# R's first powers as single-precision products, idle products from a tile cleared by VectorE, and one GpSimd wait, in a graph network kernel on eight cores

**Profile.** The page is one execution under the profiler, slowest core; times in us unless marked ns, Lnnn a source line. Parts: engine busy times, 40 slices in busy tenths (PEclk is TensorE's granted clock), DMA queues, the critical chain, the costliest instruction groups (busy, mean ns, idle before and its releaser), DMA issues.

```text
span 166.0 us, 2436 instructions; the slowest of 8 cores (165.1 to 166.0 us)
## 1 busy us (share of the span) xinstructions
PE 158.1 (95%) x796; PEld 129.3 (78%) x796; DVE 113.2 (68%) x238; ACT 106.8 (64%) x228; POOL 65.2 (39%) x65
## 2 busy tenths in 40 slices
PE   3999999999999999999999999999999999999980
PEld 2878788888888888888676656678789899999970
DVE  2499789986759668787998999889971223211273
ACT  5568699899788888656599999814751213201152
POOL 6160966969999998973300000422210000000000
PEclk9999999999999999999999999999999999999999
DMA  7678932111216000000000000000000000000003
GB/s 87 223 166 231 295 112 63 65 63 12 96 30 176 7 0 2 0 4 0 0 0 0 0 0 0 4 2 0 0 0 4 0 0 0 0 4 0 0 24 102
DMA packets 4043, 7.36 MB, mean 44 GB/s; under 512 B 448, under 2 KB 1216, under 8 KB 3904
## 3 DMA queue, kind: packets, MB, share of 16 engines
q1 hardware_dynamic: 3888, 7.15, 16.2%
q10 hardware_dynamic: 144, 0.07, 0.1%
HBM read 6.69 MB, written 0.52 MB: 43 GB/s over the span
## 4 chain that ended last, share of the span: by engine, by line
PE 90%; DVE 6%; ACT 1%; POOL 1%; issue 1%; DVEq 0%; POOLq 0%
PE banks L1011 71%; PE banks L1185 6%; PE banks L1043 2%; PE banks L1194 2%; PE banks L1231 1%; DVE small L714 1%; PE banks L1233 1%; PE banks L1237 1%; PE banks L1090 1%; DVE st_y L987 1%; PE banks L1038 1%; PE banks L1032 1%; DVE ag_lo L759 1%; PE banks L1210 1%; ACT rs_y L664 1%
## 5 line engine op out<-in xcount | busy, mean ns | idle before, releaser
L1011 PE MATMUL banks<-Ah_hi,X_hi 128*128 128x512 f32 x56 | 21.9, 390 | 0.0
L1011 PE MATMUL banks<-Ah_lo,X_hi 128*128 128x512 f32 x56 | 21.8, 390 | 0.0
L1011 PE MATMUL banks<-Ah_hi,X_lo 128*128 128x512 f32 x56 | 21.8, 389 | 0.0
L759 DVE TENSOR_TENSOR ag_lo<-ag,ag_hi 128x512 fp32r<-128x512 f32 x15 | 18.2, 1213 | 4.6 <-ACT ag_hi L487 3.6
L364 POOL TENSOR_TENSOR X_lo<-X_ring,X_hi 128x512 fp32r<-128x512 f32 x12 | 17.5, 1455 | 7.3 <-ACT X_hi L440 7.3
L763 DVE BATCH_NORM_STATS2 st<-zT 128x6 f32<-128x512 f32 x28 | 19.0, 682 | 0.2 <-ACT zT L494 0.2
L494 ACT ACTIVATE zT<-banks 128x512 f32<-128x512 f32 x32 | 17.4, 594 | 2.5 <-DVE st L773 2.4
L578 ACT ACTIVATE zT<-zT,small 128x1024 f32<-128x1024 f32 (+1 forms) x18 | 18.5, 1085 | 0.4 <-DVE small L810 0.4
L755 DVE TENSOR_TENSOR ag<-banks,dinv_row 128x512 f32<-128x512 f32 x16 | 11.0, 687 | 8.5 <-PE banks L1011 8.2
L965 DVE TENSOR_TENSOR V_lo<-banks,V_hi 128x256 fp32r<-128x256 f32 x12 | 4.7, 423 | 15.6 <-ACT V_hi L652 15.6
L652 ACT ACTIVATE V_hi<-banks 128x256 fp32r<-128x256 f32 x12 | 4.4, 383 | 16.2 <-PE banks L1011 16.2
(11 more groups left out here) (216 smaller groups left out, 424.6 us busy)
## 6 DMA issues: line engine op xcount, KB each, us to landing
X_ring<-x SPq DMA_DIRECT2D x14, 256.0 KB, 3.3
A_T<-adj_t SPq DMA_DIRECT2D x4, 256.0 KB, 5.8
A_n<-adj SPq DMA_DIRECT2D x1, 1024.0 KB, 9.2
X_own<-x SPq DMA_DIRECT2D x2, 256.0 KB, 4.7
out<-y_out SPq DMA_DIRECT2D x3, 128.0 KB, 1.8
raw<-weights SPq DMA_DIRECT2D x1, 320.0 KB, 4.6
vec<-vectors SPq DMA_DIRECT2D x1, 73.5 KB, 2.0
out<-y_out SPq DMA_DIRECT2D x1, 64.0 KB, 1.9
```

Source lines behind the costliest of these rows:

```text
L759: dve.tensor_tensor(ag_lo[:, b % 2], ag_32[:, b % 2], ag_hi[:, b % 2].bitcast(F32), ALU.subtract).wait_op(ag_hi_ready, b + 1, GE).then_inc ...
L1011: done = pe.matmul(dst, w, m, start=begin, stop=end, skip_group_check=shared)
```

**Old kernel.**

| what | before |
|---|---|
| median of 3 runs, us | 167.84 |
| the profiled execution's own time, us | 167.64 |
| its span, slowest core, us | 166.0 |
| TensorE busy, share of the span | 95% |
| VectorE, ScalarE, GpSimd busy | 68%, 64%, 39% |
| TensorE's share of the chain that ended last | 90% |
| first idle product starts, us | 2.57 |
| dinv ready (end of L725), us | 11.77 |

**Reference program.**

```python
# x: (16, 512, 128), adj: (512, 512); every einsum in float32
A_norm = A + eye(n)
dinv   = rsqrt(A_norm.sum(0) + A_norm.sum(1) - diagonal(A_norm))
A_hat  = A_norm * dinv[:, None] * dinv[None, :]
agg    = einsum('nm,bmd->bnd', A_hat, features)
h      = relu(batchnorm(agg.reshape(-1, d) @ W1.T + b1))
out    = batchnorm(h @ W2.T + b2)                 # then x = layernorm(x + out)
# second layer, eight steps, then x = layernorm(x + h)
w_eff  = w * clip(d, 0, 1) @ w.T
h      = x @ fc_in_w.T + fc_in_b
for _ in range(8):
    f = sigmoid(alpha) * 0.5 * (adj @ h - h) + h @ w_eff - h + x0
    h = h + (1 / 8) * f
```

**Modification.**

- `wake`, the tile of zeros, is cleared by VectorE at the start, and its first 128 columns are also the stationary side of the idle products; the tile of ones goes. Five idle products stand at the start where two stood, and one more after `r_power(1)`.
- R^2, R^3 and R^4 come from one single-precision product each of unsplit tiles instead of three products of halves, and so do R^5 to R^8. VectorE only copies R^1 to R^4 out (`R_pow`). ScalarE and GpSimd make their hi and lo parts later; VectorE splits R^5 to R^8 at batch 2.
- The centred powers 1 to 4 were one group ahead of the aggregation. Now 1 and 2 are a single-precision product right after `r_power(2)`, between the first two transposed tiles, and 3 to 8 are two groups later. The last of these stands at batch 8, in a loop where before no such group stood.
- GpSimd's low part of X for batch 2 waits until VectorE has written the first low part of the aggregate. The low part of R^1 to R^4 follows it on GpSimd.

```diff
         f_32 = at("f_32", 83.5, [P, D])
         wake = at("wake", 72, [P, N], F32R)
-        ones = at("ones", 84, [P, P], F32R)
         f_hi = at("f_hi", 84.5, [P, D], F32R)
         f_lo = at("f_lo", 85, [P, D], F32R)
         center = at("center", 85.5, [P, P], F32R)
...
         def z_bank(b, f):
             return bank[2 + FH * (b % 2) + f]
-        G_PRODUCTS = (("center", 1, 5), ("weight", 0, 3), ("weight", 3, 6), ("weight", 6, 9), ("center", 5, 9))
+        G_PRODUCTS = (("center", 1, 3), ("weight", 0, 3), ("weight", 3, 6), ("weight", 6, 9), ("center", 3, 7),
+                      ("center", 7, 9))
         A_TR_BANKS = (2, 4, 1, 5)
         def g_bank(n):
-            return bank[6 + n % 2]
+            return bank[6 + n % 2] if n else bank[7]
         def o_bank(j, e):
             return wide[3 - j % 2][:, e]
...
         POWERS = ((1, 2), (2, 3), (3, 5), (5, 9))
+        R_BANKS = (bank[6], bank[7], bank[6], bank[6])
         def relu_count(j, f, to):
...
             pool.memset(ident[:], 0.0).then_inc(id_zero, 1)
             pool.affine_select(out=ident[:], in_=ident[:], compare_op=ALU.not_equal, fill=1.0, base=0,
                                pattern=[[-1, P]], channel_multiplier=1).wait_op(id_zero, 1, GE).then_inc(id_ready, 1)
-            pool.memset(ones[:].bitcast(F32), 1.0)
             pool.memset(R_lo[:, 0].bitcast(F32), 0.0)
-            pool.memset(wake[:].bitcast(F32), 0.0)
             pool.memset(eps, EPS).then_inc(consts_ready, 1)
             pool.tensor_scalar(center[:], ident[:], 1.0 / P, 1.0, ALU.subtract, ALU.mult).wait_op(id_ready, 1, GE)
...
                 added.then_inc(g_added, 1)
             for b in range(B - 2):
+                if b == 0:
+                    pool.wait_ge(agg_split, 1)
                 x_low(b + 2)
                 if b == 0:
+                    pool.tensor_tensor(R_lo[:, 1:5], R_pow[:, 1:5], R_hi[:, 1:5].bitcast(F32), ALU.subtract).wait_op(
+                        R_hi_ready, 1, GE).then_inc(R_split, 1)
                     pool.wait_ge(Ah_ready, T)
                     pool.wait_ge(c_row_ready, 1)
                     pt_scale(0)
...
             x_high(1)
             act.activation(dinv_row[:], bank[5], ACT.Copy).wait_op(dinv_row_mm, 1, GE).then_inc(dinv_row_ready, 1)
             act.activation(W1_hi[:], w1_raw, ACT.Copy).wait_op(weights_in, 16, GE).then_inc(W1_hi_ready, 1)
-            g_store(0)
+            act.activation(R_hi[:, 1:5], R_pow[:, 1:5], ACT.Copy).wait_op(R_ready, 3, GE).then_inc(R_hi_ready, 1)
             def center_weight():
...
                         z_store(b - 1, f)
                 if b == 3:
                     act.activation(W2_hi[:], w2_raw, ACT.Copy).then_inc(W2_hi_ready, 1)
-                if F_FROM <= b < F_FROM + 4:
+                if b == 3:
+                    act.wait_ge(R_split, 2)
+                    g_store(0)
+                if F_FROM <= b < F_FROM + 5:
                     g_store(b - F_FROM + 1)
                 if b in (1, 2):
                     if b == 1:
...
                 return links[0]
+            dve.memset(wake[:].bitcast(F32), 0.0).then_inc(wake_ready, 1)
             n = linked(dve.tensor_scalar(d_cl, vec[:, DV:DV + 1], 0.0, 1.0, ALU.max, ALU.min).wait_op(vec_in, 16, GE))
             constants_link = linked(dve.tensor_scalar(one_less_diag, vec[:, DG:DG + T], -1.0, 1.0, ALU.mult, ALU.add))
...
                 a, z = POWERS[k]
                 dve.wait_ge(R_mm, k + 1)
-                src = bank[6 + k % 2][:, 0:(z - a) * D].rearrange("p (m d) -> p m d", d=D)
+                src = R_BANKS[k][:, 0:(z - a) * D].rearrange("p (m d) -> p m d", d=D)
                 scale = DT if k == 0 else 1.0
-                dve.tensor_scalar(R_hi[:, a:z], src, scale, None, ALU.mult).then_inc(R_hi_ready, 1)
-                dve.scalar_tensor_tensor(out=R_lo[:, a:z], in0=src, scalar=scale, in1=R_hi[:, a:z].bitcast(F32),
-                                         op0=ALU.mult, op1=ALU.subtract).wait_op(R_hi_ready, k + 1, GE).then_inc(
-                                             R_ready, 1)
+                dve.tensor_scalar(R_pow[:, a:z], src, scale, None, ALU.mult).then_inc(R_ready, 1)
+            def split_last_powers():
+                a, z = POWERS[3]
+                src = R_BANKS[3][:, 0:(z - a) * D].rearrange("p (m d) -> p m d", d=D)
+                dve.tensor_copy(R_hi[:, a:z], src).wait_op(R_mm, 4, GE).then_inc(R_last_hi, 1)
+                dve.tensor_tensor(R_lo[:, a:z], src, R_hi[:, a:z].bitcast(F32), ALU.subtract).wait_op(
+                    R_last_hi, 1, GE).then_inc(R_split, 1)
             r_powers(0)
...
                 if b == 1:
                     split_f()
                 if b == 2:
-                    r_powers(3)
+                    split_last_powers()
                 if b == PN_FROM - 1:
                     add_diagonal(0, Pn_32_blocks, Pn_scaled, Pn_32_ready)
                 if b == PT_FROM - 1:
...
             def r_power(k):
-                dst = bank[6 + k % 2]
+                dst = R_BANKS[k]
                 if k == 0:
                     pe.matmul(dst[:, 0:D], wTd[:], wT, start=True, stop=True).wait_op(
                         wTd_ready, 1, GE).then_inc(R_mm, 1)
                     return
                 a, z = 1, POWERS[k][1] - POWERS[k][0] + 1
                 left = POWERS[k][0] - 1
-                split_mm(dst[:, 0:(z - a) * D], R_hi[:, left], R_lo[:, left],
-                         R_hi[:, a:z].rearrange("p m d -> p (m d)"), R_lo[:, a:z].rearrange("p m d -> p (m d)"),
-                         True, True, hi=(R_ready, k)).then_inc(R_mm, 1)
+                pe.matmul(dst[:, 0:(z - a) * D], R_pow[:, left], R_pow[:, a:z].rearrange("p m d -> p (m d)"), start=True,
+                          stop=True).wait_op(R_ready, k, GE).then_inc(R_mm, 1)
             def spread(dst, values):
...
             def wake_clock(products):
                 for _ in range(products):
-                    pe.matmul(bank[0], ones[:], wake[:], start=True, stop=True)
+                    pe.matmul(bank[0], wake[:, 0:P], wake[:], start=True, stop=True)
             def aggregate_first_two():
...
             def g_mul(n):
                 kind, a, z = G_PRODUCTS[n]
-                if n >= 2:
-
-                    pe.wait_ge(F_evac, n - 1)
-                pe.wait_ge(R_ready, len(POWERS) if n else 3)
                 dst = g_bank(n)[:, 0:(z - a) * D]
+                if n == 0:
+                    pe.wait_ge(center_ready, 1)
+                    pe.matmul(dst, R_pow[:, 0], R_pow[:, a:z].rearrange("p m d -> p (m d)"), start=True,
+                              stop=True).then_inc(F_mm, 1)
+                    return
+                pe.wait_ge(F_evac, max(n - 1, 1))
+                pe.wait_ge(R_split, 2)
                 r_hi, r_lo = (r[:, a:z].rearrange("p m d -> p (m d)") for r in (R_hi, R_lo))
                 if kind == "center":
-                    pe.wait_ge(center_ready, 1)
                     pe.matmul(dst, center[:], r_hi, start=True, stop=False)
                     pe.matmul(dst, center[:], r_lo, start=False, stop=True).then_inc(F_mm, 1)
                 else:
...
                     last = pe.transpose(dst[:, u * P:(u + 1) * P], src[:, u * P:(u + 1) * P], ident[:])
                 last.then_inc(A_tr, 1)
-            pe.wait_ge(consts_ready, 1)
-            wake_clock(2)
+            pe.wait_ge(wake_ready, 1)
+            wake_clock(5)
             r_power(0)
             wake_clock(1)
+            pe.wait_ge(id_ready, 1)
             pe.wait_ge(c_ready, 1)
             spread(bank[3], c_n).then_inc(c_row_mm, 1)
             r_power(1)
+            wake_clock(1)
             for t in range(T):
                 pe.wait_ge(adj_t_in[t], 16)
                 transposed(bank[A_TR_BANKS[t]], A_T[:, t])
                 if t == 0:
                     r_power(2)
+                    g_mul(0)
                 elif t < T - 1:
                     wake_clock(1)
             r_power(3)
-            g_mul(0)
             pe.wait_ge(dinv_ready, 1)
             spread(bank[5], dinv).then_inc(dinv_row_mm, 1)
             aggregate_first_two()
...
                     pe.wait_ge(dinv_row_ready, 1)
                 hidden(b - 1)
-                if F_FROM <= b < F_FROM + 4:
+                if F_FROM <= b < F_FROM + 5:
                     g_mul(b - F_FROM + 1)
             hidden(B - 1)
```

More of the change, by code:

```diff
@@ L196, in gnn_core @@
         out_sent = sem("out_sent")
-        id_zero, id_ready, consts_ready, center_ready = (sem(n) for n in (
-            "id_zero", "id_ready", "consts_ready", "center_ready"))
+        wake_ready, id_zero, id_ready, consts_ready, center_ready = (sem(n) for n in (
+            "wake_ready", "id_zero", "id_ready", "consts_ready", "center_ready"))
         dve_link = sem("dve_link")
@@ L215, in gnn_core @@
         P2_1_hi_ready, P2_1_ready = sem("P2_1_hi_ready"), sem("P2_1_ready")
```

(4 more changed lines are left out.)

**Estimate beforehand.** TensorE, 95% busy, was taken to bound the kernel, with VectorE's chain ahead of aggregation. Savings of 0.7 and 0.3 us less losses of 0.25 and 0.15 us gave 0.6 us less: 167.2 us, between 166.3 and 168.4 us.

**After the run.** The kernel now needs 1.1% more time.

The kernel after the change took 169.53 us (median of 4 runs, 169.37 to 169.58), the kernel before 167.84 us on the same chip. The ratio is 1.0112, with a 95% interval of 1.0099 to 1.0126: slower by 1.1%. The prediction was 167.2 us, and the measured time lies above its range.

The account below looks back on a forecast made before the run.

Parts of the forecast that it names:

- Sum: 0.7 + 0.3 - 0.25 - 0.15: Whole kernel: savings at the start and at batch 0, less added loop products and a late batch 3; 0.6 us less.
- The start: Ahead of aggregation: idle products begin about 1.1 us earlier, the clock rises sooner, row sums follow the tiles; about 0.7 us saved.
- The two single-precision products: Ahead of aggregation: the three powers' products, 0.93 us, become two of about 0.45 us each at the higher clock level.
- The clock before the second tile: At the start: TensorE reaches its higher level before the second tile's transposes, since idle products begin earlier and leave fewer holes.
- GpSimd held back: Batch 0: VectorE's low part halves, about 0.3 us of TensorE's wait gone; batch 3's low part perhaps 0.15 us late.
- Two more products in the batch loop: Batch loop on TensorE: two added products of 256 columns cost about 0.25 us.
- The strongest way to the other side: At the start: clock rises no earlier, single-precision products take about 0.85 us each, row sums end 0.9 us later; 168.6 us.

**Why the prediction was wrong.**

**The main cause of the slowdown is an instruction fetch that the change moved onto the last transfer's issue.** The kernel took 169.53 instead of 167.84 us. The change adds four instructions to ScalarE's program, and so a block of that program is fetched when ScalarE issues the last write of the output instead of behind the end. That issue took 1.73 to 2.37 us instead of 0.37 us, and from TensorE's last product to the end it took 6.10 instead of 4.75 us. It was shown both ways: the changed kernel with its ScalarE waits folded into instructions (314 instead of 320 instructions) took 167.95 us, 1.0013 of the kernel before; the kernel before with four idle waits took 168.94 us, 1.0073. With 24 waits more the changed kernel took 167.89 us, as the fetch then fell where ScalarE stood idle.

The Trainium skill, "Runtime: NRT & Kernel Launch", section "Instruction fetch mechanics", states that the sequencer fetches the next block through a DMA queue of its own while it executes the current one, and that crossing a block's edge is mostly hidden. The run with 24 waits more agrees: its last fetch, at 136 to 137 us, cost nothing. The changed kernel disagrees, and here the measurement decides: its last fetch, a packet of 8,192 bytes, left about 1.35 us in view.

**"Sum: 0.7 + 0.3 - 0.25 - 0.15".** The forecast was 0.6 us less, and the kernel took 1.7 us more. The step that failed first is the sum itself: it had no term for the end of the kernel, and the end cost +1.35 us, most of the miss of 2.3 us. The diff has no line there. The rest of the miss lies in two of its terms, the start (0.8 us) and GpSimd (0.2 us). With the fetch out of the way the change is still not 0.6 us faster but 1.0013 of the time before (interval 0.9997 to 1.0028). Of the terms that it had:

- *The start, 0.7 us saved: it saved nothing.* The first aggregation product started at 12.11 us in the median core, before at 12.03 us. The idle products were to begin 1.1 us earlier; they began 0.70 us earlier, at 1.87 instead of 2.57 us. But they are four more, they have no price in the forecast, and TensorE works them off in order ahead of the first tile's transposes. On a core whose clock rose at the same moment in both kernels (7.13 and 7.15 us) those transposes began at 6.70 instead of 6.19 us. No run took idle products out, so their share is read from the traces alone.
- *The two single-precision products, part of the same term.* Ahead of the second tile's transposes they were priced at 0.45 us each, against 0.93 us for the three products of halves. The 0.93 us was read on the slowest core, at the lower clock, and 0.45 us is for the higher. At the higher clock, on the core just named, the three took 0.47 us and the two take 0.87 us. The second of the two, the centred pair, costs what it takes: with it behind the last powers' product dinv was ready 0.32 and 0.40 us earlier between two pairs of cores with a like clock.
- *The clock before the second tile, part of the same term.* The higher level was forecast before the second tile's transposes because on the slowest core the rise, at 8.87 us, had come only as they ended. It came before them on all eight cores of the changed kernel, but it had done so on six of eight already. The rise of the median core was 6.71 us after and 7.11 us before; but over all profiles it lay at 5.86 to 7.19 us with the new start (five profiles) and at 7.11 and 8.13 us with the old, so one profile of each does not show the gain.
- *GpSimd held back, 0.3 us saved less 0.15 us.* The halving of VectorE's low part of the aggregate came (1.35 to 0.69 us). But TensorE's wait of 0.52 us for it was replaced by waits of 0.42 and 0.30 us for GpSimd's two late low parts of X. From the first aggregation product to that of batch 4 it took 15.53 us before the change, 15.58 us with it, and 15.51 us with it but without GpSimd's wait: the net was nothing instead of 0.15 us.
- *Two more products in the batch loop, 0.25 us lost.* From batch 8 to batch 10 the aggregation's starts stand 8.16 us apart before and 8.42 us after: 0.26 us, as forecast.

**The strongest way to the other side** was a clock that rises no earlier, with the row sums 0.9 us later, priced at 168.6 us; its terms, 0.9 us and 0.1 us net from the loop, add up to 168.8 us. The rise came no later, and the time came out slower by another road.

What stays open: why SyncE's last issue is held too, though its program did not change. On the slowest core of the changed kernel its issue ended 0.11 us after the fetch's packet had landed, and ScalarE's another 0.90 us later (165.41 and 166.30 us, the packet 164.39 to 165.29 us). ScalarE's issue ended 0.96 to 1.01 us after the packet on all sixteen cores of the two kernels whose fetch fell there. SyncE's ended 0.11 to 0.13 us after it on fifteen; on the one left it had begun 0.16 us ahead of the packet and was not held (0.38 us). That an issue begun with the fetch waits behind it is what these times suggest; no run took the two apart, and what fills the last microsecond of ScalarE's issue is not shown.

**What to carry to other kernels.**

After a change, look at the end of the timeline too, and at the instruction packets in the view of the transfers: a handful of waits more or fewer on an engine can move a later fetch of its program (here by 4 waits from behind the end onto the last issue). If a fetch lands on an exposed issue, fold waits into instructions or pad where the engine stands idle, before judging what the change itself does. Idle products that should raise the clock stand in TensorE's own order: count how far they push the first real work back. Compare a product before and after at the same level of the clock. A product put between two transposes is only free if nobody waits for the second one; and where an engine is held back to spare another, count who waits for its own result next.

**What the runs showed of the hardware.**

- A fetch of instructions shows as one packet of 8,192 bytes on q14. At the end of the changed kernel, beside the output's writes, it took 0.76 to 1.37 us, and ScalarE's issue 1.73 to 2.37 us; at 136 us, with no other traffic on the core, the last fetch of the kernel with 24 waits more took 0.31 to 0.49 us.
- TensorE's rise to 2.4 GHz is not at a fixed moment of the kernel: in the kernel before it came at 5.84 to 8.87 us on the eight cores of one execution, in the changed one at 4.92 to 8.06 us. dinv follows it (11.06 us at 5.84, 11.77 us at 8.87), so a core's start alone can differ by 0.7 us, as much as the whole term forecast there.
- A VectorE subtraction of 128x512 took 0.69 us with GpSimd idle and 1.33 us beside a GpSimd subtraction of the same size.
